# Transposes of the identity on TensorE at the joints of stages, in a two-layer macaron transformer kernel

**Profiler page.** How to read it: one execution, slowest core, us unless ns; L and a number is a source line. 1 busy time by engine, 2 the same in 40 slices (tenths; PEclk the granted TensorE clock), 3 DMA queues, 4 the chain that set the end, 5 groups by cost and what they waited for, 6 DMA issues and landing times. The chain is left out here.

```text
span 2504.1 us, 38311 instructions
## 1 busy us (share of the span) xinstructions
PE 2341.9 (94%) x13466; PEld 1944.9 (78%) x13466; DVE 1517.6 (61%) x2963; ACT 1203.0 (48%) x2535; POOL 873.7 (35%) x1024
## 2 busy tenths in 40 slices
PE   6898699999999988997999999999999999997999
PEld 4665367666776667886898988889898988986887
DVE  7566966777767775324666566666666566666421
ACT  2454566666666633223554545445454545443321
POOL 2321643554435510041535335253534435221000
PEclk8899999999999999998999999999999999998999
DMA  3122121111011113011010010101010010002200
GB/s 108 34 68 82 63 64 60 52 60 51 18 60 52 43 43 101 1 35 43 9 43 9 1 43 9 43 10 43 9 39 13 1 43 9 10 13 66 70 17 17
DMA packets 63537, 97.40 MB, mean 39 GB/s; under 512 B 6906, under 2 KB 35322, under 8 KB 61818
## 3 DMA queue, kind: packets, MB, share of 16 engines
q1 hardware_dynamic: 53562, 77.19, 9.4%
q10 hardware_dynamic: 9792, 17.83, 2.2%
HBM read 83.20 MB, written 15.99 MB: 40 GB/s over the span
## 5 line engine op out<-in xcount | busy, mean ns | idle before, releaser
L2278 POOL TENSOR_SCALAR a_prob<-a_prob,a_rec 128x768 f32<-128x768 f32 x256 | 232.8, 909 | 586.9 <-DVE a_rec L2548 586.9
L2442 ACT ACTIVATE a_ph<-psum 128x768 fp32r<-128x768 f32 x256 | 207.8, 812 | 431.1 <-PE psum L2319 431.1
L2553 DVE TENSOR_TENSOR a_pl<-psum,a_ph 128x768 fp32r<-128x768 f32 x256 | 244.9, 957 | 116.6 <-ACT a_ph L2442 116.2
L2542 DVE TENSOR_REDUCE a_nmax<-psum 128x1 f32<-128x768 f32 x256 | 244.3, 954 | 55.0 <-PE psum L87 53.8
L87 PE MATMUL psum<-a_ph,a_vh 128*128 128x256 f32 x768 | 234.4, 305 | 10.5 <-DVE a_ol L2559 9.6
L2435 ACT ACTIVATE a_prob<-psum,a_nmax 128x768 f32<-128x768 f32 x256 | 229.7, 897 | 17.7 <-DVE a_nmax L2542 17.5
L87 PE MATMUL psum<-a_ph,a_vl 128*128 128x256 f32 x768 | 216.8, 282 | 0.0
L87 PE MATMUL psum<-a_pl,a_vh 128*128 128x256 f32 x768 | 216.8, 282 | 0.0
L2319 PE MATMUL psum<-ident,a_prob 128*128 128x128 f32 x1536 | 211.0, 273 | 5.3 <-DVE a_pl L2553 2.8
L2319 PEld LDWEIGHTS psum<-ident,a_prob 128*128 128x128 f32 x1536 | 178.7, 140 | 22.9 <-issue 10.8
L87 PE MATMUL psum<-a_kh,a_qh 128*128 128x384 f32 x512 | 173.6, 339 | 1.4 <-DVE a_ql L2567 1.4
(11 more groups left out here) (301 smaller groups left out, 6382.5 us busy)
## 6 DMA issues: line engine op xcount, KB each, us to landing
a_raw<-in_group SPq DMA_DIRECT2D x8, 2048.0 KB, 9.4
a_raw<-in_group SPq DMA_DIRECT2D x8, 1536.0 KB, 7.6
g_wl<-dequantised SPq DMA_DIRECT2D x22, 512.0 KB, 3.5
dq_v<-in_nf ACTq DMA_DIRECT2D x35, 256.0 KB, 2.7
dequantised<-dq_turned ACTq DMA_DIRECT2D x33, 256.0 KB, 2.1
a_raw_o<-in_wo SPq DMA_DIRECT2D x16, 512.0 KB, 3.7
ix_raw<-in_idx_wq SPq DMA_DIRECT2D x16, 256.0 KB, 2.8
g_wl<-dequantised SPq DMA_DIRECT2D x44, 48.0 KB, 2.6
```

What stands on the lines that cost most here:

```text
L2278: nc.gpsimd.tensor_scalar(prob[:, v % 2, :], prob[:, v % 2, :], rec[:, v % 2:v % 2 + 1], 1.0, ALU.mult, ALU.mult).then_inc(normed, 1)
L2442: nc.scalar.activation(key_tiles(ph[:, (v // 2) % 2, :, (v % 2) * P:(v % 2 + 1) * P]), turned_banks, ACT.Copy).then_inc(pt_hi, 1)
L2542: nc.vector.tensor_reduce(nmax[:, s:s + 1], c.psum[:, 2 * s:2 * s + 2, 0:HK], mybir.AxisListType.XY, ALU.max, negate=True).then_inc(maxed, 1)
L2553: nc.vector.tensor_tensor(key_tiles(pl[:, m, :, cols]), turned_banks, f32(key_tiles(ph[:, m, :, cols])), ALU.subtract).then_inc(pt_lo, 1)
```

**Timings so far.**

| | before |
|---|---|
| median of 3 runs | 2503.69 us (2503.57 to 2505.66) |
| the profiled execution's own time, and its span | 2506.03 us, 2504.1 us |
| TensorE (PE) busy | 2341.9 us, 94% of the span |
| weight load (PEld) busy | 1944.9 us, 78% |
| VectorE (DVE) busy | 1517.6 us, 61% |
| ScalarE (ACT) busy | 1203.0 us, 48% |
| GpSimd (POOL) busy | 873.7 us, 35% |
| mean granted TensorE clock | 0.979 |

**Reference program.**

```python
x = x + 0.5 * _L0_ffn_ref(_layernorm(x, axis=-1), ...)   # x @ W.T + bias, plus 8 LoRA products of rank 16
x = x + _L0_attn_ref(_layernorm(x, axis=-1), ...)        # latent attention, 32 heads, an indexer keeps 128 of 256 keys
x = x + 0.5 * _L0_ffn_ref(_layernorm(x, axis=-1), ...)   # the same weights again
x = x + 0.5 * _L1_ffn_ref(_layernorm(x, axis=-1), ...)   # silu(x @ dq1.T) * (x @ dq2.T) @ dq3.T, width 1376, weights through NF4
x = x + _L1_attn_ref(_layernorm(x, axis=-1), ...)        # 32 heads, 8 key heads, 512 cached keys and the token's own
x = x + 0.5 * _L1_ffn_ref(_layernorm(x, axis=-1), ...)
```

**Change tried.** A helper `keep_warm(c, pe, bank, n)` issues n transposes of the 128x128 float32 identity on TensorE into the first 128 columns of a PSUM bank. It is called at 16 places: at the end of the block in setup, ffn0, latents, attention0, attention1 and the first ffn1, and between the transposes of the norm, or just ahead of them, in ffn0, latents, ffn1 and attention1. Nothing reads what it writes. Over one execution that is 297 more transposes: 14 in setup, 26 in the first ffn0 and 22 in the second, 58 in latents, 36 in attention0, 48 in the first ffn1 and 28 in the second, and 65 in attention1. No other instruction is altered.

```diff
--- before.py
+++ after.py
@@ -91,6 +91,12 @@
 def three(wh, wl, xh, xl):
 
     return [(wh, xh), (wh, xl), (wl, xh)]
+
+
+def keep_warm(c, pe, bank, n):
+
+    for _ in range(n):
+        pe.transpose(c.bank(bank)[:, 0:P], c.ident[:, :], c.ident[:, :])
 
 
 def f32(ap):
@@ -341,6 +347,8 @@
                 pe.wait_ge(scaled, 1)
                 for k in range(KT):
                     pe.matmul(c.bank(k), la[:, k * P:(k + 1) * P], lb[:, :], start=True, stop=True).then_inc(merged, 1)
+                pe.wait_ge(ident_made, 2)
+                keep_warm(c, pe, 7, 14)
 
 
 NF_SCALE = 2.0 ** 10
@@ -624,9 +632,12 @@
 
                 for t in range(TT):
                     norm.turn(pe, t)
+                    if t == 1:
+                        keep_warm(c, pe, 6, 4 if resumed else 8)
                     if t:
                         product_of(t - 1)
                 product_of(TT - 1)
+                keep_warm(c, pe, 6, 18)
 
             @block.scalar
             def _(act):
@@ -780,6 +791,8 @@
                         last.then_inc(down, 1)
 
                 for t in range(6):
+                    if t in (2, 4, 5):
+                        keep_warm(c, pe, 6, 8 if t == 2 else 10)
                     norm.turn(pe, t)
                 pe.wait_ge(norm.lo_done, 4)
                 gate_up(0)
@@ -791,6 +804,8 @@
                     if i == 0:
                         pe.wait_ge(norm.lo_done, TT)
                     down_of(i)
+                if ahead:
+                    keep_warm(c, pe, 0, 20)
 
             @block.scalar
             def _(act):
@@ -1012,6 +1027,8 @@
 
                 for t in range(TT):
                     norm.turn(pe, t)
+                    if t == 1:
+                        keep_warm(c, pe, 6, 6)
                     if t:
                         project(t - 1)
                     if t == TT - 2:
@@ -1020,8 +1037,10 @@
                 turn(2)
                 turn(3)
                 project(TT - 1)
+                keep_warm(c, pe, 6, 36)
                 for t in range(HALF, TT):
                     turn(t)
+                keep_warm(c, pe, 6, 16)
 
             @block.scalar
             def _(act):
@@ -1746,6 +1765,7 @@
                 groups(pe, group)
                 for t in range(TT):
                     output(NG0 - 1, t)
+                keep_warm(c, pe, 0, 36)
 
             @block.scalar
             def _(act):
@@ -2404,10 +2424,16 @@
                 zero_g = Group(None, 0)
                 for n, item in enumerate((("keys", 0, 0), ("kv", 0, 0), ("kv", 0, 1), ("keys", 0, 1), ("query", 0, 0))):
                     work(zero_g, item, n)
+                    if n == 0:
+                        keep_warm(c, pe, 6, 12)
+                keep_warm(c, pe, 6, 8)
                 scores(zero_g, 0, 0)
                 scores(zero_g, 0, 1)
                 for t in range(4, TT):
+                    if t == 6:
+                        keep_warm(c, pe, 6, 11)
                     norm.turn(pe, t)
+                keep_warm(c, pe, 6, 8)
                 pe.wait_ge(norm.lo_done, TT)
                 work(zero_g, ("query", 0, 1), FIRST_ITEMS - 1)
                 walk(pe, step)
@@ -2424,6 +2450,7 @@
                     if t >= 4:
                         pe.wait_ge(work_read, tail + t - 3)
                     output(t, c.bank(t % 4)).then_inc(work_done, 1)
+                keep_warm(c, pe, 6, 26)
 
             @block.scalar
             def _(act):
```

**Estimate beforehand.** TensorE, 94% busy, sets the pace over most of the span, but idles at joints at the lower clock. 12 us from five low stretches plus 3 from smaller dips less 3 for delays: net 12 us, 2491.5 us, range 2483 to 2499.

**Effect.** The edit saved 0.54% of the run time.

The kernel with the change takes 2490.68 us (median of 6 runs, 2489.81 to 2491.50), the kernel before beside it 2503.63 us (6 runs). The ratio is 0.9946 with a 95% interval of 0.9936 to 0.9956: 13.0 us faster. The two profiled executions lie further apart, 2506.03 and 2490.92 us, because that of before was 2.4 us above its median; leads read from the two traces add up to 15.1 us for that reason. Among the experiments one execution in the slow state, 5433.26 us with the fillers at block ends alone, is left out of its median.

A forecast was written before the change was run, and what follows sets the result against it.

The forecast's parts named there:

- The ceiling: At stage joints: TensorE's 43.6 us of work in six low-clock stretches would take half at the upper level, at most 21.8 us back.
- six low stretches: Spells at stage joints with granted clock 0.50 to 0.51 for 7 to 17 us; TensorE busy 43.6 us in all.
- Two thirds of 17.9 us: Share of the 17.9 us left without the first stretch expected to shorten the path, 12 us; VectorE sets part of the time.
- the five stretches counted in: The six low-clock stretches at joints without the first; 17.9 us could come back there, two thirds expected, 12 us.
- 3 us off for fillers in front of released work: Loss of 3 us where fillers stand ahead of work already released, since TensorE takes its instructions in order.
- 3 us from smaller dips: Gain of 3 us from smaller clock dips outside the six stretches, put at perhaps 2 to 4 us.
- The 36 fillers take 4.9 us of a wait of 5.8 us, so the clock should stand: At the longest joint wait, 5.8 us on VectorE, 36 fillers take 4.9 us, leaving little idle time, so the clock holds.
- The first stretch, after setup, mostly lost: Counted out: 14 fillers are 1.9 us against a long wait for the first normalised rows, so its 3.9 us mostly stay lost.
- The price of a filler, 0.137 us: TensorE time per added transpose at the upper clock, 0.137 us; all 297 take 41 us.
- the way to the other side: Fillers too few to hold the clock cost twice; a fifth delay real work, 16 us: 2513 us; chance of slower 0.05.

**Why the prediction was right, and where it was not.**

The main cause of the 13.0 us: at the joints of stages TensorE ran its first transposes and products of the next stage at the lower of two clock levels, and the fillers between those transposes bring the upper level back earlier. The time at the lower level fell from 105 to 40 us. In the second ffn0 the first twelve products, the same in both kernels, start over 3.00 us in place of 4.84. VectorE's lead (how much earlier it starts the same instruction than in the kernel before) grows by the same 1.84 us over them. With only the 149 inner fillers (those between a stage's first transposes and products), half of all, the kernel took 2492.98 us where the whole change took 2491.84 and the kernel before 2508.85. More instructions at the same places are not enough: with 297 fillers that move 2 columns in place of 128 the kernel took 2556.65 us beside 2508.43, with 158 us at the lower level.

- **The total.** Forecast was 2491.5 us, from 2483 to 2499; measured 2490.68. That it came so close is in part luck: terms were off in opposite ways, and the clock fell at a joint where the forecast had it stand.
- **The ceiling.** Half of TensorE's busy time in six low stretches was taken as the most that could come back, 21.8 us. That held. By the leads of VectorE's instructions before and behind each, in the order of time, they gave back 1.74 - 1.22 + 1.56 + 1.88 + 1.88 + 3.77 = 9.6 us. (Ahead of the first the changed kernel was 0.84 us behind, and other places gave 6.4 us: together the 15.15 us of the two traces.) The largest yield was at the entry of attention1: 4.4 us came back of (4.52 + 5.27)/2 = 4.9, half of TensorE's busy time in its two dips.
- **Two thirds of 17.9 us, that is 12 us, for the five stretches counted in: too much.** It was 7.9 us, with the fillers' own delays in it.
- **3 us off for fillers in front of released work: seen at one place in the change.** At the end of latents 16 fillers took 3.57 us at the lower clock and held the next stage back by 1.8 us, so the lead fell from 3.1 to 1.9 us; without that loss the five stretches would have given some 9.7 us.
- **3 us from smaller dips: too little.** Two dips with fillers gave 2.2 us (start of latents) and 2.5 us (norm inside attention1). TensorE was busy for 6.03 and 5.27 us at the lower level in them, so up to 5.7 us could come back in these two alone. Another 1.7 us came at the opening of attention0, where no filler stands: the clock fell later in its first 16 matmuls, which took 2.79 us in place of 3.65. That was luck for the forecast, as no term of it stands for this, and it made good the loss at the end of latents.
- **"The 36 fillers take 4.9 us of a wait of 5.8 us, so the clock should stand": wrong.** They took 4.09 us, and 2.17 us of the wait remained. These lie between the end of one block and the start of the next, behind the last of the fillers, and the clock fell to 0.50 there with the change too (a mean of 0.84 over 902.5 to 913 us). With the 148 block-end fillers alone (those behind a block's last product) it was still 0.50 when the first products ran: such a kernel won 7 us (2501.32 beside 2508.43), the inner ones alone 14 us (2494.14). Fillers at a block's end moved the fall and not the return: the upper level was back 7 us after the stage's first transposes without inner fillers and 3.6 us after them with. The Trainium skill, "TensorE: Matmul & The Clock Gate", section "What's actually happening", has the clock at 1.2 GHz by default and lets activity release it to 2.4 GHz; the trace agrees (with the inner fillers alone, granted clock 0.50 over 906 to 910 us, in which the stage's work begins, and 0.92 over the next 4 us).
- **The first stretch, after setup, mostly lost: right, by a small margin.** 1.74 of its 3.9 us came back in this pair of traces.
- **The price of a filler, 0.137 us, and that it delays released work: right in kind.** Measured 0.131 us over all, 0.11 at the upper clock (36 in 4.09 us) and 0.22 at the lower (16 in 3.57 us). With twice as many at every place the kernel took 2507.17 us beside 2508.43 for the one before, at the best clock of all, 0.994: of 31 us more filler about 15 us lay on the path (2507.17 less the 2491.84 of the change, on another chip). Of the way to the other side that was named, fillers too few to hold the clock and in front of released work, 2513 us, that kernel shows the second half alone: they delayed work at the upper clock.

**What to carry to other kernels.**

Read the granted clock in small windows at every joint, and count TensorE's busy time at the lower level, not the time: a low clock while TensorE waits is free, and what can come back is at most half of what it does there. Put a few fillers between the first sparse instructions of the new stage, just ahead of the dense work. Those at the end of a block mostly use up slack, and as soon as they outlast the other engines they hold back the whole stage. Tune their number at each place on the chip, since twice as many gave the whole gain back, and look at the lead of another engine's instructions joint by joint, because a loss at one hides in the sum.

**What was not expected of the hardware.**

- TensorE can be busy by the profile and still be clocked down: in a norm with fillers that load the identity and move 2 columns it was busy for 14.70 of 15.00 us at a granted clock of 0.50.
- A float32 matmul of 2 columns is not cheap: it shows as two matmuls with two weight loads. At the lower clock 16 of them took 6.83 us, 0.43 us each, where 16 float32 transposes of 128 columns, one matmul each, took 3.57 us, 0.22 us each.
- A kernel's mean clock and its time need not go together: 0.985 gave 7 us, 0.987 gave 14 us, and 0.994 gave nothing.
- Fillers do not close the whole of a joint: at the end of attention0 the next stage began 2.17 us after the last of 36 fillers, and 2.17 us after the last of 72.
